# Two narrow attentions: the output product moved to the end of its step, and half of every second PSUM copy given to ScalarE

### What does this kernel compute?

```python
def _L0_attn_ref(x, W_attn, W_proj):
    q, k, v = jnp.split(x @ W_attn, 3, axis=-1)          # then (B, 16, T, 8)
    att = jnp.einsum('bhqd,bhkd->bhqk', q, k) * (1.0 / math.sqrt(hd))
    att = jnp.where(causal, att, -jnp.inf)
    att = jax.nn.softmax(att, axis=-1)
    att = att * decay_weight_matrix(T)
    y = jnp.einsum('bhqk,bhkd->bhqd', att, v)
    return y.transpose(0, 2, 1, 3).reshape(B, T, HEAD_QKV) @ W_proj

def _L1_attn_ref(inputs, rotation_params, entangle_params):
    x = inputs.reshape(B, T, 16, 8).transpose(0, 2, 1, 3)
    q = x * rotation_params[None, :, None, :]
    k = x * entangle_params[None, :, None, :]
    attn_weights = jax.nn.softmax(jnp.einsum('bhid,bhjd->bhij', q, k) * scale, axis=-1)
    out = jnp.einsum('bhij,bhjd->bhid', attn_weights, x)
    return out.transpose(0, 2, 1, 3).reshape(B, T, EMBED_DIM)
```

### What does the change do?

In the first attention TensorE issues `finish` after the turn of the step and not before it, and VectorE adds the result to x after the copy of the turned tile and not before it. In the second attention, for every second tile (t even), VectorE copies bank 4 (heads 0 to 3) alone, and ScalarE copies bank 5 (heads 4 to 7) between the fourth and the fifth exponential of the step. A new semaphore, half_copied, tells TensorE of it.

```diff
--- before.py
+++ after.py
@@ -875,10 +875,10 @@
         o_sb = s.sb("o", [P, 2, H, DH])
         oT = s.sb("oT", [P, 2, P] if projected else [P, 2, 4, P])
         mask4 = s.sb("mask4", [P, 4])
-        (masked, p_made, p_taken, q_set, v_set, k_ready, scored, maxed, exped, row_summed, row_inverted, evened, turned, copied, summed,
+        (masked, p_made, p_taken, q_set, v_set, k_ready, scored, maxed, exped, row_summed, row_inverted, evened, turned, copied, half_copied, summed,
          o_copied, o_turned, inverted, normed, out_made, added, consts, rest_seen) = (s.sem(n) for n in (
              "masked", "p_made", "p_taken", "q_set", "v_set", "k_ready", "scored", "maxed", "exped", "row_summed", "row_inverted",
-             "evened", "turned", "copied", "summed", "o_copied", "o_turned", "inverted", "normed", "out_made", "added",
+             "evened", "turned", "copied", "half_copied", "summed", "o_copied", "o_turned", "inverted", "normed", "out_made", "added",
              "consts", "rest_seen"))
         O_BANK, X_BANK = 6, 7
         lead = Lead(nc, G, s, tag, (4, 5, O_BANK, O_BANK))
@@ -893,6 +893,8 @@
         O_of = lambda s_: G.ps[:, O_BANK, 2 * s_ * P:2 * (s_ + 1) * P].rearrange("p (i q) -> p i q", i=2)
         o_packed = G.ps[:, O_BANK, 0:P]
         by_head = lambda a, h: a.rearrange("p (h k) -> p h k", h=h)
+        halved = lambda t: not projected and t % U == 0
+        halves_before = lambda t: 0 if projected else (t + U - 1) // U
 
         @block.sync
         def _(sp):
@@ -933,6 +935,7 @@
                 else:
                     pe.wait_ge(exped, t + 1)
                 after(pe, copied, t)
+                after(pe, half_copied, halves_before(t))
                 for g in range(8):
                     mm = nc.tensor.transpose(T_all[:, g * P:(g + 1) * P], probs[:, t % 4, g, :], G.c["ident"])
                 mm.then_inc(turned, 1)
@@ -940,6 +943,7 @@
             def times_v(t):
                 b, s_ = at(t)
                 pe.wait_ge(copied, t + 1)
+                after(pe, half_copied, halves_before(t + 1))
                 if s_ == 0:
                     if projected:
                         pe.wait_ge(p_taken, b + 1)
@@ -999,10 +1003,6 @@
                     keep_clock(nc, G, X_BANK, 5)
                 if projected and s_ == 0 and b + 1 < NB:
                     project(b + 1)
-                v = t - OUT_LAG
-                out_due = 0 <= v < STEPS and v % U == U - 1
-                if projected and out_due:
-                    finish(v // U)
                 if projected and 1 <= t < NQ:
                     lead.tensor(pe, t)
                 if not projected and t < 2:
@@ -1011,7 +1011,8 @@
                     if t == T_LAG:
                         lead.wait(pe, QUAD)
                     turn(t - T_LAG)
-                if not projected and out_due:
+                v = t - OUT_LAG
+                if 0 <= v < STEPS and v % U == U - 1:
                     finish(v // U)
 
         @block.scalar
@@ -1039,6 +1040,11 @@
                 act.wait_ge(summed, t + 1)
                 after(act, o_turned, b - 1)
                 nc.scalar.copy(oT[:, b % 2, 2 * s_:2 * s_ + 2, :], O_of(s_)).then_inc(o_copied, 1)
+
+            def take_half(v):
+                act.wait_ge(turned, v + 1)
+                after(act, summed, v - 1)
+                nc.scalar.copy(probsT[:, v % 2, 4:8, :], by_head(G.ps[:, 5, :], 4)).then_inc(half_copied, 1)
 
             lead.scalar(act, 0)
             if projected:
@@ -1056,10 +1062,14 @@
                     if projected:
                         after(act, row_inverted, t - 1)
                     for g in range(8):
+                        if g == 4 and t >= T_LAG and halved(t - T_LAG):
+                            take_half(t - T_LAG)
                         total = row_sum[:, t % 2, g:g + 1] if projected and g < ON_ACT else None
                         ins = nc.scalar.activation(probs[:, t % 4, g, :], S_of(t)[:, g * P:(g + 1) * P], ACT.Exp,
                                                    bias=neg_max[:, t % 2, g:g + 1], accum_out=total)
                     ins.then_inc(exped, 1)
+                elif t - T_LAG < STEPS and halved(t - T_LAG):
+                    take_half(t - T_LAG)
                 if projected and s_ == 0 and b + 1 < NB:
                     take(b + 1)
                 if projected and 1 <= t < NQ:
@@ -1133,9 +1143,6 @@
                     lead.rest.late(dve, nc.vector, 0, t + 1 + t)
                 if projected and t == 0:
                     lead.rest.late(dve, nc.vector, 0, 2)
-                done = t - OUT_LAG
-                if projected and 0 <= done < STEPS and done % U == U - 1:
-                    add(done // U)
                 if T_LAG <= t < STEPS + T_LAG:
                     v = t - T_LAG
                     dve.wait_ge(turned, v + 1)
@@ -1143,11 +1150,15 @@
                     if projected:
                         nc.vector.tensor_tensor(probsT[:, v % 2, :, :], by_head(T_all, 8),
                                                 G.c["decay"].unsqueeze(1).broadcast_to([P, 8, P]), ALU.mult).then_inc(copied, 1)
+                    elif halved(v):
+                        nc.vector.tensor_copy(probsT[:, v % 2, 0:4, :], by_head(G.ps[:, 4, :], 4)).then_inc(copied, 1)
                     else:
                         nc.vector.tensor_copy(probsT[:, v % 2, :, :], by_head(T_all, 8)).then_inc(copied, 1)
                 v = t - OUT_LAG
                 if 0 <= v < STEPS and v % U == U - 1:
-                    if not projected:
+                    if projected:
+                        add(v // U)
+                    else:
                         normalize(v // U)
                     seen(v // U)
 
```

### What did one profiled run look like?

The page is one execution under the profiler, slowest core; times in us unless marked ns, Lnnn a source line. Parts: engine busy times, 40 slices in busy tenths (PEclk is TensorE's granted clock), DMA queues, the critical chain, the costliest instruction groups (busy, mean ns, idle before and its releaser), DMA issues. The chain is left out here.

```text
span 1534.3 us, 28289 instructions
## 1 busy us (share of the span) xinstructions
PE 1337.8 (87%) x9638; PEld 881.7 (57%) x9647; DVE 1180.6 (77%) x2536; ACT 881.0 (57%) x2677; POOL 772.5 (50%) x736
## 2 busy tenths in 40 slices
PE   6997978899799999898998987999997678877894
PEld 3565545555577775563333433788886434446894
DVE  7998767699587775465899998777776787988664
ACT  4774533487577772215777774767675244444663
POOL 5666553223564441414998998332335132454554
PEclk9999989999999999999999999999999789878898
DMA  8000000000000000002000000000001300001353
GB/s 317 1 2 1 2 1 1 1 2 2 1 1 1 2 2 0 1 5 96 0 1 1 0 1 1 2 2 1 2 2 41 104 1 1 1 1 58 107 164 101
DMA packets 38496, 39.50 MB, mean 26 GB/s; under 512 B 2129, under 2 KB 35537, under 8 KB 37585
## 3 DMA queue, kind: packets, MB, share of 16 engines
q1 hardware_dynamic: 36304, 33.48, 6.6%
q0 software_dynamic: 2048, 4.20, 0.9%
HBM read 23.52 MB, written 14.16 MB: 25 GB/s over the span
## 5 line engine op out<-in xcount | busy, mean ns | idle before, releaser
L837 POOL TENSOR_TENSOR l_xattn_probs<-l_xattn_probs,l_xattn_recip 128x512 f32<-128x512 f32 x128 | 133.1, 1040 | 222.4 <-DVE l_xattn_recip L776 221.9
L1060 ACT ACTIVATE l_attn_probs<-ps,l_attn_neg_max 128x128 f32<-128x128 f32 x512 | 145.7, 391 | 46.9 <-DVE l_attn_neg_max L1129 46.9
L2802 POOL TENSOR_TENSOR l_mamba_hc<-l_mamba_h,l_mamba_c 128x512 f32<-128x512 f32 x128 | 160.5, 1283 | 0.0
L2724 DVE TENSOR_TENSOR_SCAN l_mamba_h<-ps,l_mamba_dBx 128x512 f32<-128x512 f32 x128 | 152.4, 1211 | 0.9
L2495 PE MATMUL ps<-l_mamba_hc,w_const 128*128 128x512 f32 x256 | 135.6, 616 | 16.9 <-POOL l_mamba_hc L2802 16.3
L771 DVE COPY l_xattn_probsT<-ps 128x512 f32<-128x512 f32 x128 | 87.9, 687 | 67.5 <-PE ps L623 67.5
L246 POOL TENSOR_TENSOR rs<-rs,neg_half 128x4 f32<-128x4 f32 (+1 forms) x32 | 43.4, 1356 | 148.8 <-DVE rs L240 148.7
L722 ACT ACTIVATE l_xattn_probs<-ps,l_xattn_neg_max 128x128 f32<-128x128 f32 x256 | 92.0, 390 | 42.0 <-DVE l_xattn_neg_max L766 42.0
L2621 ACT ACTIVATE ps<-l_mamba_th,l_mamba_w_a_bias,l_mamba_w_a_scale 128x508 f32<-128x508 f32 x128 | 97.8, 781 | 19.0 <-DVE l_mamba_h L2724 18.2
L722 ACT ACTIVATE l_xattn_probs<-l_xattn_biased,l_xattn_neg_max 128x128 f32<-128x128 f32 x256 | 99.4, 391 | 12.6 <-DVE l_xattn_neg_max L766 12.6
L623 PE MATMUL ps<-w_const,l_xattn_probs 128*128 128x128 f32 x512 | 80.8, 280 | 10.1 <-DVE l_xattn_probsT L771 5.3
(11 more groups left out here) (595 smaller groups left out, 3646.1 us busy)
## 6 DMA issues: line engine op xcount, KB each, us to landing
sorted_in<-l_nothing SPq DMA_DIRECT2D x4, 1344.0 KB, 11.4
sorted_out<-l_wide SPq DMA_DIRECT2D x8, 512.0 KB, 3.6
w_early<-in_l_moe SPq DMA_DIRECT2D x1, 3688.0 KB, 11.8
l_large<-sorted_in SPq DMA_DIRECT2D x4, 576.0 KB, 6.7
w_l_xattn<-in_l_xattn SPq DMA_DIRECT2D x1, 2176.0 KB, 18.3
l_large<-sorted_in SPq DMA_DIRECT2D x4, 512.0 KB, 5.0
w_early<-in_l_xattn SPq DMA_DIRECT2D x1, 1890.0 KB, 11.3
sorted_out<-l_wide SPq DMA_DIRECT2D x4, 320.0 KB, 2.5
```

The lines of the kernel that those rows point to most:

```text
L837: nc.gpsimd.tensor_tensor(probs[:, D % 2, n, :, :], probs[:, D % 2, n, :, :], along(recip[:, D % 2, n, :], [P, HALF, P]), ALU.mult).then_i ...
L1060: ins = nc.scalar.activation(probs[:, t % 4, g, :], S_of(t)[:, g * P:(g + 1) * P], ACT.Exp, bias=neg_max[:, t % 2, g:g + 1], accum_out=total)
L2724: nc.vector.tensor_tensor_scan(flat(h[:, t % 2, half, :, :]), G.ps[:, DA_BANK[half], :], flat(dBx[:, t % 2, half, :, :]), 0.0, ALU.mult, A ...
L2802: nc.gpsimd.tensor_tensor(heads4(hc[:, t % 4, half, :]), h[:, t % 2, half, :, :], c_sb[:, t % 3, :, :], ALU.mult).then_inc((hc0_set, hc1_s ...
```

### How long did it take before?

| what | us |
|---|---|
| measured time, median of 3 (range) | 1538.16 (1536.29 to 1543.37) |
| the profiled execution, its own time | 1536.1 |
| span of its trace | 1534.3 |
| busy: PE / DVE / ACT / POOL | 1337.8 / 1180.6 / 881.0 / 772.5 |
| exponentials of both attentions, first and last start | 18.3 and 391.2 |
| last of them in the first attention | about 134 |

### Did it help?

New time over old: 1.0051, so slower.

The changed kernel takes 1544.3 us (median of 20 runs) beside 1538.16 us for the kernel before: 1.0051 times as long, with a 95% interval of 1.0036 to 1.0067. It is slower: the medians are 6.1 us apart, and the interval is 5.5 to 10.3 us. Its profiled execution took 1546.18 us with a span of 1544.4 us.

A forecast was written before the change was run, and what follows sets the result against it. The prediction took TensorE and VectorE as nearly full, with TensorE letting through only its own gaps. It summed -0.5 us (first attention) and -1.1 us (second) to -1.6 us, giving 1536.6 us, range 1530 to 1543 us.

The forecast's parts named there:

- about 5.5: Second attention, ScalarE: 4.9 us busy per batch plus 0.59 us for the half copy, still under the 6.0 us batch.
- the added 0.59 us: Second attention: ScalarE's extra work per batch from taking over half of VectorE's copy.
- the strongest way to end slower: Second attention: ScalarE's copy delays exponentials, scores and turn, 9.4 us more, 1547.6 us; chance 0.09 for slower by over 0.5%.
- 1.1 us of VectorE's 8.6: Second attention: VectorE's shorter copy saves 8.6 us over 16 batches, but TensorE's gaps let about 1.1 us through.
- -0.5 us: First attention: net change from moving the output product and its addition, TensorE's recovered gaps against waiting statistics.
- a gain from TensorE's gaps: First attention: the moved output product can win back part of TensorE's small gaps, 1.8 us over some 118 us.
- 0.5 us for statistics that follow their addition: First attention, VectorE: statistics directly after their add wait 0.4 us in 13 batches, so 0.5 us in 16.

### Why was the prediction wrong?

**The main cause.** The half copy on ScalarE makes a batch of the second attention 6.39 us long where it was 6.01. With the half copy alone the kernel took 1544.92 us, 1.0036 times the time before; the whole change took 1544.3 us, against 1538.16. ScalarE did have time for the copy: it was busy 25.95 of 30 us after the change. What had no room was the order. A ring of waits is a chain in which each instruction starts as soon as the one before it is done, and which comes back to where it began; whatever is added to it lengthens the period.

Before the change such a ring ran over two batches: the turn (transposition) of the output on TensorE, two more tiles in TensorE's queue up to the turn of the odd tile, VectorE's copy of it, the normalization and the row maximum on VectorE, eight exponentials and the copy of the sums on ScalarE, and the turn of the output two batches later. Its links add up to 12.02 us, the two batches, and the output's turn waits in it for the copy of the sums. An equal copy put among the exponentials, whose result nobody reads and which relieves nobody, made a batch 6.26 us: ScalarE's longer row alone is enough for 0.25 of the 0.38 us. The half copy also closes a shorter ring, of one batch: turn of the odd tile, VectorE's copy of it, normalization, row maximum, four exponentials, half copy, and again the turn, which must not overwrite what is being copied. Its start-to-start times in the changed kernel are 1.10, 2.28, 1.24, 1.02 and 0.75 us, together 6.39, and every link of it starts when the one before is done. That this shorter ring sets the 6.39 us, 0.13 above what the longer row alone gives, is read from the trace; no run took out its wait alone. With the half copy moved ahead of the exponentials the wait was gone, but the exponentials then stood behind a copy that waited 0.62 us for the turn of the even tile, and a batch took 6.32 us.

**What the pace explains of the kernel's time.** Times 16 batches 0.38 us would be 6.1 us, exactly the distance of the medians, and that is partly chance. Eleven batches ran at that pace, 4.2 us in all, and between the first row maximum and the last addition of the stage the trace of the half copy alone is 4.5 us longer than that of before (109.0 and 104.5 us). The rest, 1.6 us between the medians, is not assigned; the first attention has at most 0.8 of it.

**The step that failed: judging ScalarE by its load.** The prediction counted ScalarE busy "about 5.5" of 6.0 us per batch, "still under the step", and took the added 0.59 us for free. The measured copy (602 ns) and the load (25.95 of 30 us, 5.5 of 6.39) were right. But the work was added in a ring with nothing to spare, and the prediction used this only as the strongest way to end slower: exponentials, scores and turn late by 16 x 0.59 = 9.4 us, 1547.6 us. This named the right place and half the path. The next turn, which waits for the half copy, is in the new ring; the scores two steps on are not, and in the old ring the way goes through the copy of the sums. Of each 0.59 us 0.38 came out. The likeliest case should have followed the copy of the sums in ScalarE's queue to TensorE's turn of the output: the trace of before already showed that turn waiting for it, in 7 batches.

**TensorE's room was also mis-sized.** The prediction took TensorE's gaps from its busy share, 29.64 of 30 us, and let 1.1 us of VectorE's 8.6 come out. With the turn of the output one step later and the half copy in place a batch took 5.75 us, with TensorE busy 65.00 of 65 us. So TensorE's room was 6.01 - 5.75 = 0.26 us a batch, as an estimate 4.2 us in 16, four times what was counted. The Trainium skill, page Perfetto Trace Analysis, section Identifying the Most-Contended Engine, says that the busy share of matmuls is not a good measure of how close TensorE is to the roofline. The trace agrees in part: before the change TensorE was busy 98.8% of the 30 us that the prediction used and 96.8% of a wider stretch (62.91 of 65 us), when its row needed 5.75 of 6.01, 95.7%.

**The first attention: a wrong sign, and small.** The prediction had -0.5 us, a gain from TensorE's gaps less 0.5 us for statistics that follow their addition. With this part alone a batch took 7.38 us in place of 7.33, at most 0.8 us in all, and the kernel 1.0007 times the time before (0.9981 to 1.0032), so its sign is shown by the pace and not by the kernel's time. The gaps on TensorE gave nothing back (busy 29.54 us of 30 before the change and 29.50 after it). VectorE, busy 29.09 us before and 29.05 after, had next to no gaps of its own. Before, the addition started ahead of the copy, and behind the copy came only the statistics:

```profile
75.31 0.24 DVE L1092 TENSOR_TENSOR x<-x,ps 128x128 f32<-128x128 f32 x1
75.46 1.22 DVE L1144 TENSOR_TENSOR l_attn_probsT<-ps,w_const 128x1024 f32<-128x1024 f32 x1
...
76.59 0.28 DVE L281 BATCH_NORM_STATS2 st<-x 128x6 f32<-128x128 f32 x1
76.79 1.21 DVE L1129 TENSOR_REDUCE l_attn_neg_max<-ps 128x8 f32<-128x1024 f32 x1
```

After:

```profile
75.50 1.19 DVE L1151 TENSOR_TENSOR l_attn_probsT<-ps,w_const 128x1024 f32<-128x1024 f32 x1
...
76.60 0.28 DVE L1102 TENSOR_TENSOR x<-x,ps 128x128 f32<-128x128 f32 x1
76.91 0.29 DVE L281 BATCH_NORM_STATS2 st<-x 128x6 f32<-128x128 f32 x1
...
77.12 1.21 DVE L1139 TENSOR_REDUCE l_attn_neg_max<-ps 128x8 f32<-128x1024 f32 x1
```

Start to start, the addition took 0.15 us when the next instruction did not need it, and 0.31 us when the statistics waited for it. The dependence was priced at 0.03 us (the idle time before the statistics), and the lost overlap, 0.16 us, was left out. Of it 0.05 us a batch came out; what took up the rest was not tested.

**The range.** 1530 to 1543 us ended 1.3 us below the median of 1544.3. The cause is the half copy: it stood in the sum as -1.1 us, and with it alone the kernel took 1.0036 times the time before (1.0011 to 1.0061), 5.5 us more.

**What stays open.** What the wait of the odd turn for the half copy costs without anything else changed, and what makes up the 1.6 us between the stage's 4.5 and the medians' 6.1.

### What carries over to other kernels?

An engine with idle time can still have no room. Before moving work to it, look in the trace of before for the ring that sets the period: start at an instruction that waits, go to what released it, from there back along that engine's queue to the next wait, and so on until the same instruction comes again. Start-to-start times along any list of that kind add up to the period, so the sum is no evidence; that each link starts just when the one before is done is. Work put on such a ring lengthens the period even on an engine with idle time, as ScalarE had here. A short wait of the busiest engine for a less busy one is where to start looking: here 0.18 us, in every second batch. The Trainium skill, page Perfetto Trace Analysis, section Optimizing Scalar/DVE Operations, says that work may be moved to ScalarE when VectorE is saturated; here VectorE was busy 61.55 of 65 us, and the move cost 0.38 us a batch (6.01 to 6.39). With the consumer of ScalarE's next result, the turn of the output, put one step later, the same move won 0.24 us (5.99 to 5.75), and the later turn without the move only 0.02.

### What did the runs show of the hardware that was not expected?

On ScalarE an extra copy of 512 columns whose own record is 602 ns long took only 0.46 to 0.48 us from its start to that of the next exponential, since the records of two neighbours overlap. On VectorE part of such an overlap is lost where an instruction needs the result of the one before it: for an addition of 128x128 values 0.31 us in place of 0.15.

VectorE's addition to x in the second attention lasted 0.29 us before the change and in the changed kernel, but 0.41 to 0.42 in all eleven where it ran at the same time as two TENSOR_TENSOR instructions on GpSimd, as it happened to do with the later turn of the output and no half copy. Why was not tested.
